# A graph network's first layer: four windows accumulated in one PSUM bank at register offsets, and a shorter first transfer of edge numbers

## The chip, the cores and the metric

The kernel runs on one core of one Trainium2 chip. The metric is device time in microseconds. A core has TensorE (PE; its weight loads are shown as PEld), VectorE (DVE), ScalarE (ACT), GpSimd (POOL), and SyncE (SP), which here only issues transfers. Each engine works through its own instruction queue, and semaphores order the engines among each other.

## The reference

There are 100,000 nodes with 32 features and 50,000 edges, sorted by target `dst`. Three rounds of mean aggregation come first; this text is about the first of them.

```python
edge_index = jnp.stack([src, dst])
x = _layernorm(x + _L0_gnn_ref(x, edge_index, 3))   # three rounds, below
x = _layernorm(x + _L1_gnn_ref(x, edge_index, edge_attr_16, ...))  # edge MLPs, sums both ways, node MLP

def _L0_gnn_ref(x, edge_index, num_layers):
    cnt = segment_sum(ones, dst, num_segments=N)
    denom = jnp.maximum(cnt, 1.0)[:, None]
    final = x * scale
    for _ in range(num_layers):
        summed = segment_sum(x[src], dst, num_segments=N)
        x = summed / denom
        final = final + x * scale
    return final
```

## The kernel before, in words

Everything that the change touches lies in `front()`, the part from the start to the end of the three rounds. The edges are cut into 98 chunks of 512 (`NCH`, `CE`), a chunk into 4 tiles of 128 (`U`). The nodes are 784 blocks of 128 (`NBLK`). `node_sums` keeps, for every block, 32 features per partition. As edges are sorted by target, the targets of one tile lie within a window of 4 blocks (`WB`), which begins at the tile's base, `base_row[tile]`.

**The numbering.** VectorE, TensorE and ScalarE first turn edge numbers into one-hot positions, weights and lists (lines 466 to 721). The result `list_ready` releases the layers. In this part VectorE also forms `rel_chunk`, the distance of each tile's base from the base of its chunk's first tile (line 633), and at the end a flag from several checks (`top`, `bads`), which chooses a short or a long way for what follows.

**The gathers.** GpSimd fetches the source rows of a chunk by four indirect transfers (line 435) into `ring`, which holds 65 chunks. For the first 5 chunks it takes the numbers from `first_ids`, a transfer of 2,560 numbers that ScalarE's queue issues first of all (line 1004), for later ones from `src_get`. It waits for `first_in` once, before chunk 0. SyncE copies each gathered chunk to memory (`keep`, line 940).

**The first layer**, chunk by chunk `n`, works in two sets of buffers (`n % 2`):

- ScalarE (`lane_hots`) makes one-hot lanes for three of the four tiles, three squares (line 1069) and one activation (line 1074), after the sums of chunk `n-2`. It also clears groups of 16 blocks of `node_sums` ahead of use (line 1092).
- VectorE (`products`) makes the fourth tile's lanes (line 733) and multiplies the gathered rows by their weights into `spread`, 4 tiles of 4 blocks of 32 columns (line 735).
- TensorE multiplies lanes and products: 4 fp32 matmuls of 128 columns, two instructions each, into four separate quarters of `bank[n % 2]` (line 902).
- VectorE (`adds`), after the products of chunk `n+1`, loads the four bases into registers (line 746), waits for the sums, and adds the four quarters to `node_sums` one after the other at the registers' offsets (line 753), each after the one before, as the windows may overlap.
- SyncE stores a group of 16 blocks to memory once enough chunks are added (line 981), and writes a group of zeros to another table behind it (line 983).

The second and third layer work on 2 tiles per chunk and already add one window of 11 blocks (`SPAN`) by 352 columns. GpSimd starts the second layer's gathers (line 453) when all stores of the first have landed.

The functions that the diff touches:

## Time and profile before

| what | value |
|---|---|
| median of 3 runs | 2458.87 us (2456.64 to 2467.71) |
| the profiled execution's own time | 2468.57 us |
| span of the profile | 2466.9 us |
| PE, DVE busy in the span | 1718.5 us, 1977.2 us |
| ACT, POOL busy in the span | 1253.6 us, 1759.4 us |

The span goes from the first to the last instruction that the profiler recorded; the execution's own time is 1.7 us longer. An engine's busy time is a mean over stages with different limits. In the rows, a line such as "L753" is the line of the kernel whose instruction it is; "x4" counts instructions that were merged into one row; the brackets at a row's end tell how long the engine had been idle before it, and whose work ended that.

### The profile page before, as it was taken

To read this page: it belongs to the slowest core of one execution; us is meant where nothing else is said; L and a number is where in the kernel's file an instruction comes from. 1 tells how busy PE (TensorE), PEld (TensorE's weight loads), DVE (VectorE), ACT (ScalarE), POOL (GpSimd) and SP (SyncE) were. 2 spreads that over 40 slices of the span, in tenths; PEclk is the share of its full clock that TensorE was granted. 3 is DMA by queue.
4 is the path that set the end of the run, shared out by engine and by line. 5 is a ranking of instruction groups with operands and counts; after the bars stand their busy time and mean duration, and the time that the engine had idled before them with its cause. 6 is when DMAs were issued, how large, how long until landed. Compare 5 with 4: busy or idle time off the path is not lost. (4 is left out here: it accounts for less than half of the span.)

```text
span 2466.9 us, 62157 instructions
## 1 busy us (share of the span) xinstructions
PE 1718.5 (70%) x18847; PEld 1272.1 (52%) x18847; DVE 1977.2 (80%) x6080; ACT 1253.6 (51%) x3021; POOL 1759.4 (71%) x1492
## 2 busy tenths in 40 slices
PE   0334457765666566665888887888888888658886
PEld 0223346654555455553555565555555555446664
DVE  2998988884555499997998888888988898748887
ACT  0769667773444366664444444444444444336654
POOL 6877777766777677764888888888888888843331
PEclk9999986776666666667979889889888889779998
DMA  2035224446989633335555555555555555457875
GB/s 54 10 89 146 53 70 141 138 137 156 211 203 210 150 115 107 115 105 116 100 98 94 93 94 95 96 96 95 95 95 93 93 94 93 55 138 190 201 187 120
DMA packets 553045, 286.13 MB, mean 116 GB/s; under 512 B 354304, under 2 KB 470888, under 8 KB 552912
## 3 DMA queue, kind: packets, MB, share of 16 engines
q1 hardware_dynamic: 351484, 236.05, 34.5%
q0 software_dynamic: 87808, 22.57, 12.8%
q10 hardware_dynamic: 113620, 26.05, 5.5%
q8 instruction: 46, 0.75, 0.1%
q14 instruction: 87, 0.71, 0.1%
HBM read 180.98 MB, written 103.48 MB: 115 GB/s over the span
## 5 line engine op out<-in xcount | busy, mean ns | idle before, releaser
L1738 POOL DMA_INDIRECT backward<-h_sums,h_put_src x392 | 637.6, 1627 | 137.4 <-issue 82.0
L435 POOL DMA_INDIRECT ring<-in_x_dram,src_get x308 | 325.0, 1055 | 93.9 <-issue 91.4
L895 PE MATMUL bank<-spread,lanes 128*128 128x256 f32 x392 | 208.9, 631 | 191.8 <-ACT lanes L1074 100.3
L1074 ACT ACTIVATE lanes<-off,one 128x256 f32<-128x256 f32 (+1 forms) x294 | 159.8, 544 | 219.2 <-PE bank L898 166.4
L1728 POOL DMA_INDIRECT h_y_src<-y_rows,get_c x196 | 208.5, 1064 | 82.1 <-issue 82.1
L753 DVE TENSOR_TENSOR node_sums<-node_sums,bank 128x128 f32 (+1 forms) x588 | 213.4, 363 | 66.8 <-PE bank L898 14.9
L453 POOL DMA_INDIRECT ring<-means,get_c x196 | 201.3, 1027 | 81.5 <-issue 59.5
L453 POOL DMA_INDIRECT late<-means,get_c x196 | 200.7, 1024 | 70.6 <-issue 48.2
L902 PE MATMUL bank<-spread,lanes 128*128 128x128 f32 x784 | 162.3, 373 | 68.5 <-DVE spread L735 45.9
L895 PEld LDWEIGHTS bank<-spread,lanes 128*128 128x128 f32 x392 | 88.4, 280 | 221.8 <-ACT lanes L1074 122.2
L2000 PE MATMUL bank<-h_unpack,h_s_part 128*32 128x512 bf16 x588 | 200.4, 494 | 0.0
L902 PEld LDWEIGHTS bank<-spread,lanes 128*128 128x128 f32 x784 | 141.9, 272 | 88.8 <-issue 45.9
L2007 PE MATMUL bank<-h_feat_t,w1e 128*128 128x512 f32 x196 | 123.1, 713 | 65.3 <-ACT h_feat_t L2078 64.7
L1613 PE MATMUL bank<-h_hi,h_hot 128*128 128x32 bf16 x1568 | 131.2, 180 | 49.8 <-DVE node_sums L1621 49.0
L1951 PEld LDWEIGHTS bank<-h_y_hi,h_pick 128*128 128x128 bf16 x1568 | 120.5, 97 | 80.5 <-issue 80.5
L735 DVE TENSOR_TENSOR spread<-ring,into_c 128x512 f32<-128x512 f32 x98 | 67.9, 693 | 116.3 <-DMA ring<-means,get_c 114.8
L1604 DVE TENSOR_SCALAR h_hot<-steps,hot_at 128x512 bf16<-128x512 f16 x392 | 157.2, 402 | 0.0
L2177 POOL COPY s_fb<-node_sums 128x512 f32 (+1 forms) x49 | 34.0, 694 | 167.2 <-PE bank L2204 158.5
L1613 PEld LDWEIGHTS bank<-h_hi,h_hot 128*128 128x128 bf16 x1568 | 121.6, 97 | 56.6 <-DVE node_sums L1621 52.9
L1951 PE MATMUL bank<-h_y_hi,h_pick 128*128 128x32 bf16 x1568 | 130.3, 179 | 26.0 <-DVE h_y_lo L1837 26.0
L1965 PE MATMUL bank<-w2e,h_hid 128*128 128x64 f32 x784 | 125.9, 312 | 19.4 <-ACT h_hid L2088 14.0
L1069 ACT ACTIVATE off<-lane_no,lane_c_at 128x128 f32<-128x128 f32 x392 | 135.0, 391 | 3.4
(312 smaller groups left out, 5979.4 us busy)
## 6 DMA issues: line engine op xcount, KB each, us to landing
means<-node_sums SPq DMA_DIRECT2D x98, 256.0 KB
backward<-zeros SPq DMA_DIRECT2D x98, 256.0 KB, 3.0
h_y_win<-y_lanes SPq DMA_DIRECT2D x392, 64.0 KB
h_rows<-src_padded SPq DMA_DIRECT2D x98, 256.0 KB
x_in<-means SPq DMA_DIRECT2D x49, 256.0 KB, 3.3
y_rows<-y_out SPq DMA_DIRECT2D x49, 256.0 KB
y_lanes<-y_out SPq DMA_DIRECT2D x49, 256.0 KB
h_at<-place_dram SPq DMA_DIRECT2D x98, 128.0 KB
```

The costliest lines, as they stand in the source:

```text
L435: pool.indirect_dma_start(ring[n % RING][:, u, :], None, x, bass.IndirectOffsetOnAxis((get[SRC][:, n, u:u + 1] if n >= FIRST else first_id ...
L453: pool.indirect_dma_start(row[:, j, :], None, means[k - 1], bass.IndirectOffsetOnAxis(get_c[:, CW * c + j:CW * c + j + 1].bitcast(U32), 0) ...
L753: v.tensor_tensor(out=o, in0=o, in1=bank[n % 2][:, u * w * D:(u + 1) * w * D].rearrange("p (m d) -> p m d", m=w), op=ALU.add).then_inc(add ...
L895: nc.tensor.matmul(bank[h][:, 0:w], lanes[h][:, 0, :], spread[h][:, 0:w], start=True, stop=False)
L902: ins = nc.tensor.matmul(bank[h][:, u * w:(u + 1) * w], lanes[h][:, u, :], spread[h][:, u * w:(u + 1) * w], start=True, stop=True)
L1074: nc.scalar.activation(lanes[h][:, 0:t, :], off[:, 0:t, :], ACT.Relu, bias=one[:, 0:1], scale=-1.0).then_inc(lanes_ready, 1)
L1604: return nc.vector.tensor_scalar(hot[:, u, :], steps[:, :], hot_at[:, bass.ds(c, 1), u:u + 1].squeeze(1), None, ALU.is_equal)
L1613: ins = nc.tensor.matmul(banks[u // 2][:, at:at + w], hot[:, u, m * P:(m + 1) * P], part[:, u, 0:w], start=(i == 0), stop=(i == len(parts) ...
L1728: pool.indirect_dma_start(y_src[n % AHEAD][:, j, :], None, means[2], bass.IndirectOffsetOnAxis(get_c[:, CW * n + j:CW * n + j + 1].bitcast ...
L1738: pool.indirect_dma_start(backward[u // 2], bass.IndirectOffsetOnAxis(ix_put[m % 2][:, u:u + 1].bitcast(U32), 0), sums[m % 2][:, u, 0:D], ...
L1951: ins = nc.tensor.matmul(y_bank[:, u * D:(u + 1) * D], pick[h][:, m, u * P:(u + 1) * P], part[:, u, m, :], start=(m == i == 0), stop=(m == ...
L2000: ins = nc.tensor.matmul(bank[h][3 * D:, :], part[:, a, :], unpack[h][:, a, :], start=(a == i == 0), stop=(a == CW - 1 and i == 2))
```

## The change

In the first layer TensorE now clears 416 columns of the bank by one bf16 matmul of zeros, loads from `far_row` the four distances of the tiles from the chunk's first base into registers, and accumulates the four products on the cleared columns at those offsets. VectorE then loads one base and adds 13 blocks (`REST` = 9 + 4), 416 columns, at once. VectorE makes `far_row` (the distance, held between 0 and 9) and its maximum in the numbering; a distance over 9 joins the flag that chooses the long way. `node_sums` grows by two blocks, and the semaphore `added` counts one per chunk in all layers. The transfer of the first edge numbers becomes two, one for chunk 0 and one for chunks 1 to 4, each with its own semaphore, and GpSimd waits for the second only before chunk 1.

```diff
+    FAR = 9
+    REST = FAR + WB
...
-        node_sums = sb("node_sums", [P, NBLK + SPAN, D])
+        node_sums = sb("node_sums", [P, NBLK + max(SPAN, REST), D])
...
+                far_row = tmp("far_row", [1, TILES], I32)
...
-                    return min((2 * U * c + SLACK + SPAN - 1) // GB, NG)
+                    return min((2 * U * c + SLACK + max(SPAN, REST) - 1) // GB, NG)
...
-                    return chunks + (k - 1) * NCH + U * NCH if k else U * chunks
+                    return k * NCH + chunks
...
-                        pool.wait_ge(first_in, 16)
                         for n in range(NCH):
+                            if n < 2:
+                                pool.wait_ge(first_in[n], 16)
...
+                        v.tensor_scalar(far_row[:, :], rel_chunk[0:1, :], 0.0, float(FAR), ALU.max, ALU.min)
+                        v.tensor_reduce(top[:, 4:5], rel_chunk, AX, ALU.max)
...
+                        v.tensor_scalar(bads[:, 4:5], top[:, 4:5], float(FAR), None, ALU.is_gt)
...
                         def adds(n):
                             k, c = divmod(n, NCH)
-                            t, w = (1, SPAN) if k else (U, WB)
+                            w = SPAN if k else REST
...
                             bases = nc.values_load_multi_w_load_instructions(
-                                base_row[0:1, c * U:c * U + t], engines=[nc.vector.engine], min_val=0, max_val=NBLK,
+                                base_row[0:1, c * U:c * U + 1], engines=[nc.vector.engine], min_val=0, max_val=NBLK,
...
                             dve.wait_ge(summed, n + 1)
-                            for u in range(t):
-                                hold(dve, added, added_by(k, c) + u)
-                                o = node_sums[:, bass.ds(bases[u], w), :]
-                                v.tensor_tensor(out=o, in0=o, in1=bank[n % 2][:, u * w * D:(u + 1) * w * D].rearrange(
-                                    "p (m d) -> p m d", m=w), op=ALU.add).then_inc(added, 1)
+                            hold(dve, added, n)
+                            o = node_sums[:, bass.ds(bases[0], w), :]
+                            v.tensor_tensor(out=o, in0=o, in1=bank[n % 2][:, 0:w * D].rearrange("p (m d) -> p m d", m=w),
+                                            op=ALU.add).then_inc(added, 1)
...
+                        no_lanes, no_rows = (zeros[:, 0:m // 2].bitcast(BF16) for m in (P, REST * D))
                         for n in range(3 * NCH):
...
-                                for u in range(t):
-                                    ins = nc.tensor.matmul(bank[h][:, u * w:(u + 1) * w], lanes[h][:, u, :],
-                                                           spread[h][:, u * w:(u + 1) * w], start=True, stop=True)
+                                far = nc.values_load_multi_w_load_instructions(
+                                    far_row[0:1, c * U:(c + 1) * U], engines=[nc.tensor.engine], min_val=0, max_val=FAR,
+                                    skip_runtime_bounds_check_because="the row is bounded to it")[1]
+                                nc.tensor.matmul(bank[h][:, 0:REST * D], no_lanes, no_rows, start=True, stop=False)
+                                for u in range(U):
+                                    ins = nc.tensor.matmul(bank[h][:, bass.ds(far[u] * D, w)], lanes[h][:, u, :],
+                                                           spread[h][:, u * w:(u + 1) * w], start=False, stop=(u == U - 1))
...
-                            act.dma_start(first_ids[:, :], src[0:FIRST * CE].rearrange("(t p) -> p t", p=P)
-                                          ).then_inc(first_in, 16)
+                            for i, (a, b) in enumerate(((0, 1), (1, FIRST))):
+                                act.dma_start(first_ids[:, a * U:b * U], src[a * CE:b * CE].rearrange("(t p) -> p t", p=P)
+                                              ).then_inc(first_in[i], 16)
```

## Rows read from the trace of the kernel before

**Rows 1.** Busy time by stretch, first layer; columns PE, PEld, DVE, ACT, POOL, clock, DMA.

```profile
340.00:559.00 219.00, 154.77 (x754) 135.10 (x754) 177.35 (x565) 169.70 (x424) 157.96 (x158) 0.72 0.44 137
```

**Rows 2.** Timeline of one chunk of the first layer: start, duration (us), instruction.

```profile
403.32 0.68 DVE L735 TENSOR_TENSOR spread<-ring,into 128x512 f32<-128x512 f32 x1
...
403.92 1.57 DVE L753 TENSOR_TENSOR node_sums<-node_sums,bank 128x128 f32 x4
404.10 2.05 PE L902 MATMUL bank<-spread,lanes 128*128 128x128 f32 x8 [0.33 <-issue]
```

**Rows 3.** Timeline, the layer's third and last chunks and the next layer's first.

```profile
337.97 0.69 DVE L735 TENSOR_TENSOR spread<-ring,into 128x512 f32<-128x512 f32 x1
...
541.26 1.13 PE L902 MATMUL bank<-spread,lanes 128*128 128x128 f32 x8 [0.24 <-issue]
...
545.10 0.94 POOL L435 DMA_INDIRECT ring<-in_x_dram,src_get  x1 [0.30 <-issue]
...
559.31 0.69 DVE L735 TENSOR_TENSOR spread<-ring,into 128x512 f32<-128x512 f32 x1
...
563.61 0.33 SPq L981 DMA_DIRECT2D means<-node_sums  x1
...
569.31 0.94 POOL L453 DMA_INDIRECT ring<-means,get_c  x1 [0.30 <-issue]
...
572.22 0.69 DVE L735 TENSOR_TENSOR spread<-ring,into_c 128x512 f32<-128x512 f32 x1 [8.64 <-DMA ring<-means,get_c]
```

**Rows 4.** The start: timeline of transfer and gathers, and the transfer's landing.

```profile
0.80 0.45 ACTq L1004 DMA_DIRECT2D first_ids<-in_src_dram  x1
...
18.50 1.18 POOL L435 DMA_INDIRECT ring<-in_x_dram,first_ids  x1 [11.48 <-DMA first_ids<-in_src_dram]
...
23.86 0.94 POOL L435 DMA_INDIRECT ring<-in_x_dram,first_ids  x1 [0.30 <-issue]
...
DMA to landing us min/median/max: 17.4/17.4/17.4
```

**Rows 5.** Timeline of GpSimd and VectorE around GpSimd's longest gather.

```profile
78.84 18.78 POOL L435 DMA_INDIRECT ring<-in_x_dram,src_get  x1 [0.30 <-issue]
...
78.66 22.00 DVE L593 TENSOR_TENSOR node_sums<-lane_no,node_sums 128x512 bf16<-128x512 f32 x36
```

**Rows 6.** Groups by line and shape: count, busy us, mean ns, idle before.

```profile
L902 PE MATMUL bank<-spread,lanes 128*128 128x128 f32 x784 | 162.3, 373 | 68.5 <-DVE spread L735 45.9 <-issue 16.1 <-ACT lanes L1074 5.3
...
L753 DVE TENSOR_TENSOR node_sums<-node_sums,bank 128x128 f32 x392 | 112.1, 286 | 46.9 <-ACT node_sums L1092 3.4 <-DVE node_sums L753 1.4 <-PE bank L902 0.5
...
L753 DVE TENSOR_TENSOR node_sums<-node_sums,bank 128x352 f32 x195 | 100.8, 517 | 19.6 <-PE bank L898 14.9 <-issue 0.6
...
L712 DVE TENSOR_REDUCE node_sums<-hot_at 128x1 f32<-128x392 f32 x1 | 0.6, 561 | 0.0
```

**Rows 7.** Register loads by line: count, duration ns min/median/max.

```profile
L746 DVEq TENSOR_LOAD <-base_row x294: 300/343/821, 332.5 to 1106.7; - x147
...
L2355 PEldq TENSOR_LOAD <-flag x1: 491/491/491, 1121.6 to 1121.6; - x1
```

**Rows 8.** Timeline of ScalarE where it waits for nobody.

```profile
336.06 0.98 ACT L1069 ACTIVATE off<-lane_no,lane_at 128x128 f32<-128x128 f32 x3
...
339.78 0.98 ACT L1069 ACTIVATE off<-lane_no,lane_at 128x128 f32<-128x128 f32 x3
```

**Rows 9.** Single lines of TensorE: count, duration ns min/median/max.

```profile
L902 PE MATMUL bank<-spread,lanes x784: 274/421/580, 334.0 to 561.6; 128*128 128x128 f32 x196
...
L2000 PE MATMUL bank<-h_unpack,h_s_part x588: 379/390/634, 1135.4 to 2135.8; 128*32 128x512 bf16 x196
...
L1951 PE MATMUL bank<-h_y_hi,h_pick x1568: 176/176/209, 1132.5 to 2129.6; 128*128 128x32 bf16 x196
```

**Rows 10.** TensorE alone by stretch; columns busy, granted clock, DMA share, GB/s.

```profile
375.00:380.00 5.00, 4.42 (x20) 0.50 0.45 147
505.00:510.00 5.00, 2.38 (x18) 1.00 0.42 128
```

More of the change, by code:

```diff
@@ L251, in carve @@
                     taken[0] += words
-                    assert taken[0] <= (NBLK + SPAN - SCRATCH) * D
+                    assert taken[0] <= (NBLK + max(SPAN, REST) - SCRATCH) * D
                     t = (t if dt == F32 else t.bitcast(dt))[0:shape[0], 0:n]
@@ L274, in front @@
                 order_bad, order_any = carve([NCH, 3]), carve([NCH, 1])
-                top, bads, bad = carve([P, 4]), carve([P, 4]), carve([P, 1])
+                top, bads, bad = carve([P, 5]), carve([P, 5]), carve([P, 1])
                 ones_col, trash_i = carve([P, 1]), carve([P, 1, 1], I32)
@@ L336, in front @@
                 pick_off, pick_too = fsem("pick_off"), fsem("pick_too")
-                first_in = fsem("first_in")
+                first_in = [fsem(f"first_in{i}") for i in range(2)]
                 slot_ready = fsem("slot_ready")
@@ L360, in group_of @@
                 def group_of(g):
-                    return node_sums[:, g * GB:min((g + 1) * GB, NBLK + SPAN), :]
+                    return node_sums[:, g * GB:min((g + 1) * GB, NBLK + max(SPAN, REST)), :]
                 def tiles_of(k):
@@ L886, in _ @@
                                          ).then_inc(counted, 1)
+                        no_lanes, no_rows = (zeros[:, 0:m // 2].bitcast(BF16) for m in (P, REST * D))
                         for n in range(3 * NCH):
-                            h, k = n % 2, n // NCH
+                            h, (k, c) = n % 2, divmod(n, NCH)
                             t, w = (CW, WC * D) if k else (U, WB * D)
@@ L1104, in _ @@
                             root(g)
-                        nc.scalar.copy(group_of(NG), zeros[:, 0:SPAN * D].rearrange("p (b d) -> p b d", d=D)
+                        nc.scalar.copy(group_of(NG), zeros[:, 0:max(SPAN, REST) * D].rearrange("p (b d) -> p b d", d=D)
                                        ).then_inc(cleared, 1)
```

## The prediction

> **What bounds the kernel now.** The first view is the table of the page: 2466.9 us on one core. The page's chain of waits reaches back only through the last stage, so it says nothing of the first layer, and I read that layer from timelines and groups. The view by stretches gives the layer as 340 to 559 us: VectorE busy 177.35 of 219 us, ScalarE 169.70, GpSimd 157.96, TensorE 154.77 [rows 1]. The timeline of single chunks shows who sets the pace. VectorE writes the products (0.68 us from 403.32), begins the four additions 0.08 us before that row ends (1.57 us from 403.92), and starts the next chunk when they are over. TensorE starts its eight instructions 0.10 us after the products end, having idled 0.33 us [rows 2]. So VectorE bounds the loop. From chunk 2 (337.97) to chunk 97 (559.31) there are 95 steps in 221.34 us, 2.33 us each [rows 3].
>
> The reader must also see the engine that feeds the layer. GpSimd issues its first gather at 18.50, after 11.48 us of waiting for the edge numbers, though its tables were done by 7.02 [rows 4]; one of its gathers lasts 18.78 us while VectorE runs through a row of 36 comparisons [rows 5]; and the last gather of the layer is issued at 545.10 and ends at 546.04 [rows 3]. In the next layer the second gather of a chunk ends at 570.25 and its product begins at 572.22 [rows 3], 1.97 us later. Chunk 97's product could therefore begin at 548.0 now. It begins at 559.31, so VectorE's pace costs 11.3 us against the feed, and the feed itself starts 11.5 us late.
>
> **The additions.** Four additions and the gaps between them are 1.57 us a chunk. One addition of 416 columns takes, from 0.286 us for 128 and 0.517 us for 352 columns [rows 6], 1.03 ns per column more: 0.583 us. VectorE loses 0.99 us a chunk and its own pace becomes 2.33 - 0.99 = 1.34 us. Its register load stays one instruction (0.343 us at the median, a third of the 294 with four values [rows 7]) and lies beside the products, since the additions start without a gap [rows 2].
>
> **ScalarE is late next.** Unhindered it goes from one chunk's squares at 336.06 to those two chunks later at 339.78 [rows 8], 1.86 us a chunk with its share of the clearing copies. The wider windows move one copy a chunk earlier in half of the chunks and add none: no price, since ScalarE has 49 of 219 us to spare in this layer [rows 1]. The last clearing copy grows from 352 to 416 columns, less than 0.1 us on an engine with time to spare.
>
> **TensorE gains work.** First the clearing matmul of 416 bf16 columns. A bf16 matmul of 512 columns takes 0.390 us at the median, one of 32 columns 0.176 [rows 9]; the slope, 0.45 ns, times 416 gives 0.19 us. Eight fp32 instructions take 1.13 us in some chunks [rows 3] and 2.05 in others [rows 2], which are the two granted levels (1.00 and 0.50 in stretches of each [rows 10]); at the lower I double the clearing to 0.37. So TensorE needs 1.32 us a chunk at 2.4 GHz and 2.42 at 1.2.
>
> Then the load of four registers. No row shows one in this layer on TensorE. Bounds: 0.30 us, the least of VectorE's loads, and 0.49 us, TensorE's own load of the flag [rows 7]; I take 0.49, the same engine's. It stands behind the three waits, ahead of everything TensorE issues for the chunk, so only VectorE and ScalarE wait for it through the sums. While TensorE is still busy with the chunk before, it is hidden. When chunk n-1 is done, VectorE needs 0.05 + 0.58 for the addition and 0.84 for lanes and products of n+1 (2.33 - 1.57, and the 0.08 by which the rows overlap), then comes a wake-up of 0.10 and the load of 0.49: 2.06 us, under the 2.42 of chunk n at the lower clock. At the higher the loop over two chunks is 2.06 + 1.32 = 3.38 us, 1.69 each, under ScalarE's 1.86. If the cover is gone, it costs 0.49 a chunk. The register offsets of the matmuls themselves are bounded by nothing and by the gap between VectorE's additions, which have such offsets and a wait each: (1.57 - 4 x 0.286) / 3 = 0.14 us [rows 2, 6], 0.57 us a chunk for four tiles. I take nothing: those additions wait for one another and the matmuls of a chunk don't; the bound stays for the rivals.
>
> So a chunk takes 1.86 us at the higher level and 2.42 at the lower. The mean of TensorE's rows is 0.373 us [rows 6] between 0.274 (fastest) and 0.421 (median, low level) [rows 9]: 67% of the chunks run low today. At the lower level TensorE is busy 4.42 of 5 us, at the higher 2.38 of 5, so more than half of the time it stands idle before the grant falls [rows 10]. The new loop leaves 0.5 of 1.86 us idle instead of 1.2 of 2.33, and nearly none at the low level, so I take a third of the chunks low: 0.67 x 1.86 + 0.33 x 2.42 = 2.04 us. The two ends are 1.86 and 2.42.
>
> The Trainium skill, "TensorE: Matmul & The Clock Gate", section "Why this matters for your kernels", asks for a TensorE kept busy without gaps to stay at full clock. By that rule the share at the low level goes to zero and the pace to 1.86; the trace bears out its direction, with the fall coming after the idler stretches.
>
> **The front.** Two operations on 392 columns (a clamp on one partition, and a maximum whose like takes 0.561 us [rows 6]) and two tiny ones come on VectorE ahead of the layer; bounded by nothing and 1.1 us, twice the maximum, I take 0.9, as VectorE is what the look-up waits for there. With the load, the clearing and the shorter addition, chunk 2's product moves from 337.97 to about 338.7. Chunk 97 follows at 338.7 + 95 x 2.04 = 532.5.
>
> **The first numbers.** Chunk 0's 512 numbers are a fifth of the transfer, which landed 17.4 us after its issue [rows 4]: about 0.8 + 3.5 = 4.3. GpSimd can then gather from 7.1 and waits for the second transfer where it now waits for the one. Four gathers (18.50 to 23.86, 5.36 us) move ahead of that wait. The rest lands when everything does now, put off by what the gathers add to the transfers under way; how much no row shows. Ends are 0 and 5.36; I take 5.0, near the upper one, as four rows of gathers are little beside 2,048 single numbers. The 18.78 us row starts 0.18 us after VectorE's run and ends before it [rows 5], so it belongs to VectorE's time, and GpSimd enters it four gathers ahead. On its queue nothing else is passed; on ScalarE's the weights' transfers move back by one issue (0.45 us [rows 4]), long before their use.
>
> So the last gather ends at 541.04 and chunk 97's product can begin at 543.0. That is later than 532.5: the feed decides, and 559.31 - 543.0 = 16.3 us are gained. Behind it stood 4.30 us to the store at 563.61 [rows 3]; after the change 0.69 + 0.15 + 0.49 + (1.32 to 2.42) + 0.05 + 0.58 = 3.3 to 4.4, some 0.4 less in the middle. The sync queue's stores wait for the same sums by a new count, and its copy of chunk 97's rows needs the landing at 543, so it isn't late. The next layer's gathers wait for those stores, and everything after them moves with them.
>
> **Sum.** 16.7 us. The profiled execution took 2468.57 us and would take 2451.9; it lies 9.7 above the median of 2458.87, from which the same gain gives 2442.2. A half per cent, 12.3 us, is about what a measurement of this kernel can tell from no change.
>
> **The rivals.** *The transfer gains nothing* (the second one lands late, or the long gather takes it back): the product begins at 548.0, gain 11.7, 2447.2. For it: the transfer's way over 17.4 us shows no cause; against it: the 11.48 us of GpSimd's idleness.
>
> *The clock stays as it is*, 67% low: pace 2.235, chunk 97 at 338.7 + 212.3 = 551.0, gain 8.7, 2450.2. For it: a stretch 88% busy is at the lower level today [rows 10]. It decides from a pace of 2.15 on, 52% low.
>
> *Slower: the load isn't hidden.* If TensorE takes it up only after its earlier matmuls, the low chunk becomes 2.91 and the high one 1.86 (1.32 + 0.49 is less). At 67% low the pace is 2.56, chunk 97 at 582, loss 22, 2481; with the offsets' 0.57 too it is 3.12 (3.48 and 2.38) and 2534. It decides where the pace passes (559.31 - 338.7) / 95 = 2.32. For it: no row of TensorE shows a load beside matmuls; against it: VectorE's loads lie beside its work. The Trainium skill, "Runtime: NRT & Kernel Launch", section "Instruction fetch mechanics", puts such a load near 0.2 us per register; four would be an estimated 0.8, and this rival's pace 2.86, 2509 us. VectorE's loads of 0.343 at the median, four values among them, speak against it [rows 7].
>
> *Not done as said*: a tile more than nine blocks past its chunk's first would send the kernel down its long way; in the inputs as drawn the largest distance is 7.
>
> **How the numbers follow.** Forecast 0.60, transfer lost 0.12, clock unchanged 0.14, slower 0.10, and 0.04 for smaller mixtures, halved between the last two signs. Faster by over 0.5% is the forecast alone, 0.60; within 0.5% are the transfer, the clock and half of the mixtures, 0.28; slower 0.12. The range runs from 2437 (the whole 5.36, the shortest way to the store, and some 0.2% of scatter) to 2454 (past the clock rival), and leaves out the slower cases and a little of the others.
>
> **What would show it.** Products of the last chunks waiting for gathers and beginning near 543; TensorE's rows at about 1.86 us spacing over most of the layer; the first gather near 7, the fifth near 19, and the last ending near 541; one addition of 0.58 us a chunk. It is wrong if a gap of half a microsecond stands ahead of each clearing matmul with VectorE and ScalarE waiting for the sums, or if the fifth gather begins after 20.

## The result and the profile after

The changed kernel takes 2434.6 us at the median (2426.4 to 2439.3, four runs), the kernel before 2459.5 in the same comparison: a ratio of 0.9887, with an interval of 0.986 to 0.9913. By that ratio it is 27.8 us less (21.4 to 34.4); the two medians by themselves differ by 24.9. The forecast was 16.7 us less; its sign held, its size did not. The profiled execution has a span of 2437.1 us, 29.8 us under the one before.

The trace after is read in the order of the prediction. First the start, by the timeline (start, duration in us, instruction, idle time before it and what ended it).

```profile
0.80 0.99 ACTq L1016 DMA_DIRECT2D first_ids<-in_src_dram  x2
...
7.77 1.18 POOL L439 DMA_INDIRECT ring<-in_x_dram,first_ids  x1 [0.75 <-DMA first_ids<-in_src_dram]
...
18.81 0.94 POOL L439 DMA_INDIRECT ring<-in_x_dram,first_ids  x1 [6.10 <-DMA first_ids<-in_src_dram]
...
79.93 18.78 POOL L439 DMA_INDIRECT ring<-in_x_dram,src_get  x1 [0.30 <-issue]
```

The first gather moved from 18.50 to 7.77 and the fifth from 23.86 to 18.81 [rows 4]: 5.05 us gained. The long gather is as long as before [rows 5].

Then one chunk in the middle of the layer, and TensorE's granted clock by stretch (columns PE, PEld, DVE, ACT, POOL, clock, DMA share, GB/s).

```profile
408.26 0.99 ACT L1081 ACTIVATE off<-lane_no,lane_at 128x128 f32<-128x128 f32 x3
...
408.80 0.68 DVE L742 TENSOR_TENSOR spread<-ring,into 128x512 f32<-128x512 f32 x1
...
408.86 0.34 PE L911 MATMUL bank<-zeros 128*128 128x416 bf16 x1 [0.90 <-ACT lanes L1086]
...
409.03 1.10 PE L913 MATMUL bank<-spread,lanes 128*128 128x128 f32 x8
409.28 0.61 ACT L1086 ACTIVATE lanes<-off,one 128x384 f32<-128x384 f32 x1
...
409.80 0.60 ACT L1104 COPY node_sums<-zeros 128x512 f32<-128x512 f32 x1
...
410.28 0.59 DVE L759 TENSOR_TENSOR node_sums<-node_sums,bank 128x416 f32 x1 [0.79 <-PE bank L913]
...
410.31 0.98 ACT L1081 ACTIVATE off<-lane_no,lane_at 128x128 f32<-128x128 f32 x3
```

```profile
340.00:380.00 40.00, 29.11 (x197) 23.84 (x197) 30.26 (x66) 38.78 (x98) 30.55 (x32) 1.00 0.50 157
...
460.00:500.00 40.00, 27.80 (x193) 22.82 (x194) 29.80 (x67) 38.96 (x99) 30.55 (x32) 1.00 0.49 155
500.00:540.00 40.00, 16.71 (x79) 14.08 (x78) 12.12 (x26) 16.79 (x43) 27.07 (x29) 0.57 0.36 107
```

ScalarE goes from one instruction to the next, busy 39 of 40 us, while VectorE now waits 0.79 us for the sums that it used to be late for, and the clearing matmul waited for ScalarE's lanes. 64 chunks, from the product at 339.22 to that at 456.97, take 1.84 us each. The eight matmuls of a chunk have the length of the full clock (1.1 us) from the layer's fourth chunk on, and the grant stays at 1.00 until the loop has caught up with the gathers, near 500; then TensorE stands idle for 2 to 4 us a chunk and the grant falls. Last, the end of the layer.

```profile
534.66 0.94 POOL L439 DMA_INDIRECT ring<-in_x_dram,src_get  x1 [0.31 <-issue]
538.74 0.29 DVE L740 TENSOR_SCALAR lanes<-steps,lane_at 128x128 f32<-128x128 f16 x1 [5.22 <-DMA ring<-in_x_dram,src_get]
538.94 0.68 DVE L742 TENSOR_TENSOR spread<-ring,into 128x512 f32<-128x512 f32 x1
...
542.47 0.59 DVE L759 TENSOR_TENSOR node_sums<-node_sums,bank 128x416 f32 x1 [2.35 <-PE bank L913]
...
547.53 0.95 POOL L457 DMA_INDIRECT ring<-means,get_c  x1 [11.92 <-DMA means<-node_sums]
...
1072.94 0.94 POOL L457 DMA_INDIRECT late<-means,get_c  x1 [0.31 <-issue]
```

The two rows of the kernel before that answer to the last two, the second layer's first gather and the third layer's last:

```profile
568.06 0.94 POOL L453 DMA_INDIRECT ring<-means,get_c  x1 [22.02 <-DMA means<-node_sums]
...
1099.14 0.94 POOL L453 DMA_INDIRECT late<-means,get_c  x1 [0.30 <-issue]
```

The last chunk waits for its gather, as forecast. But the last gather is issued at 534.66 instead of 545.10 [rows 3]: 10.4 us earlier, of which the start explains 5.05. The next layer's first gather moved from 568.06 to 547.53, so the first layer gives 20.5 us. From there to the last gather of the third layer it is 525.4 us after and 531.1 before, in layers whose work the change left as it was: another 5.7 us. The remaining 3.6 of the 29.8 fall behind the three layers.

**Where the gathers' 5 us come from.** The timeline of products and gathers, first of the kernel before, then of the changed one:

```profile
460.11 0.94 POOL L435 DMA_INDIRECT ring<-in_x_dram,src_get  x1 [0.30 <-issue]
...
461.32 0.69 DVE L735 TENSOR_TENSOR spread<-y_out,into 128x512 f32<-128x512 f32 x1
461.36 1.46 POOL L435 DMA_INDIRECT ring<-in_x_dram,src_get  x1 [0.30 <-issue]
```

```profile
408.10 0.59 DVE L759 TENSOR_TENSOR node_sums<-node_sums,bank 128x416 f32 x1
...
408.52 0.94 POOL L439 DMA_INDIRECT ring<-in_x_dram,src_get  x1 [0.30 <-issue]
...
410.98 0.69 DVE L742 TENSOR_TENSOR spread<-ring,into 128x512 f32<-128x512 f32 x1
411.02 1.46 POOL L439 DMA_INDIRECT ring<-in_x_dram,src_get  x1 [0.30 <-issue]
...
412.44 0.69 DVE L742 TENSOR_TENSOR spread<-ring,into 128x512 f32<-128x512 f32 x1
...
412.79 1.15 POOL L439 DMA_INDIRECT ring<-in_x_dram,src_get  x1 [0.30 <-issue]
```

A gather that begins under a product ends 0.81 us after the product (462.82 against 462.01; 412.48 against 411.67; 413.94 against 413.13), or after its own 0.94 us where that is later. The order of the two starts decides: in the first layer of both kernels, gathers that began from 0.03 us behind a product's start on waited for its end, and those that began 0.02 us behind it, with it or up to 0.1 us ahead of it took 0.94 to 1.00 us. One that begins under the addition is not touched (408.52 under the addition of 408.10). The product's operands both lie in SBUF, one of the addition's in PSUM. Over all gathers from 335 to 550 us: before, 19 were held and took 8.7 us more than 0.944 each; after, 13 were held and took 4.2 us more; all others together are within 0.2 us of 0.944 each. So 4.5 us of the layer's gathers went with the holds. It isn't that fewer gathers meet a product: 34 began under one after, 25 before. But after, 20 of these 34 began in the product's last fifth, where nothing is lost; before, 5 of the 25. Three gathers take 3 x 1.245 = 3.74 us and two chunks now 3.68, before 4.66; that the two rhythms now nearly keep step, and that this puts the starts there, is argued from these numbers.

The Trainium skill, "SBUF — State Buffer", section "SBUF: two separate sides", says that VectorE and GpSimd share a pair of SBUF ports, which whichever instruction starts first holds to its end; a VectorE operation with two SBUF inputs counts among them only against a GpSimd instruction that reads SBUF. The rows above agree: the gather reads its row numbers from `src_get`, which lies in SBUF, and the order of the starts decides. Which of the gather's accesses waits, no run shows; and the gather of 18.78 us [rows 5] was held through some thirty comparisons in a row, not through one. The prediction had read the hold off that gather alone and had not looked for it in the layer's loop.

### The profile page after: what moved, and what is told of

Read it like the earlier page. It is cut to its first block and busy times, and to the rows that moved or that the text cites. A ratio compares the mean times of both kernels' runs of the same rounds, so it can differ in the third digit from the quotient of the medians.

```text
span 2437.1 us, 62259 instructions
## 1 busy us (share of the span) xinstructions
PE 1706.4 (70%) x18945; PEld 1249.9 (51%) x18945; DVE 1922.7 (79%) x5789; ACT 1255.3 (52%) x3021; POOL 1747.9 (72%) x1492
## 3 DMA queue, kind: packets, MB, share of 16 engines
q1 hardware_dynamic: 351484, 236.05, 34.4%
## 5 line engine op out<-in xcount | busy, mean ns | idle before, releaser
L439 POOL DMA_INDIRECT ring<-in_x_dram,src_get x308 | 318.8, 1035 | 93.9 <-issue 90.5
L902 PE MATMUL bank<-spread,lanes 128*128 128x256 f32 x392 | 214.5, 646 | 173.0 <-ACT lanes L1086 107.8
L759 DVE TENSOR_TENSOR node_sums<-node_sums,bank 128x352 f32 (+1 forms) x294 | 158.7, 540 | 62.2 <-PE bank L913 45.2
L902 PEld LDWEIGHTS bank<-spread,lanes 128*128 128x128 f32 x392 | 89.7, 285 | 206.6 <-ACT lanes L1086 135.8
L1977 PEld LDWEIGHTS bank<-w2e,h_hid 128*128 128x128 f32 x784 | 110.2, 217 | 51.2 <-ACT h_hid L2100 49.9
L903 PEld LDWEIGHTS bank<-spread,lanes 128*128 128x128 f32 x392 | 120.3, 307 | 30.2
```

Of the source, the lines that this page charges most:

```text
L439: pool.indirect_dma_start(ring[n % RING][:, u, :], None, x, bass.IndirectOffsetOnAxis((get[SRC][:, n, u:u + 1] if n >= FIRST else first_id ...
L759: v.tensor_tensor(out=o, in0=o, in1=bank[n % 2][:, 0:w * D].rearrange("p (m d) -> p m d", m=w), op=ALU.add).then_inc(added, 1)
L902: nc.tensor.matmul(bank[h][:, 0:w], lanes[h][:, 0, :], spread[h][:, 0:w], start=True, stop=False)
L1977: ins = nc.tensor.matmul(o, hid[h][:, u * P:(u + 1) * P], w2e[:, :], start=False, stop=(u == U - 1))
```

## The experiments

### Each half alone

`split_only` is the kernel before with the two transfers, `accumulate_only` the changed kernel with one. The edit of the first, beside the transfer's own lines, which stand in the change:

```diff
-                        pool.wait_ge(first_in, 16)
                         for n in range(NCH):
+                            if n < 2:
+                                pool.wait_ge(first_in[n], 16)
```

> The kernel before with the two transfers of the first edge numbers and nothing else of the change. Collision theory (a gather that GpSimd begins just behind the start of a VectorE multiplication of two SBUF operands cannot go on until that multiplication ends, and ends 0.81 us after it): the loop keeps its 2.33 us a chunk and its phase against the gathers, so gathers of over 1.3 us still come every 9 to 12 us; the last gather ends near 541 (5.05 us earlier than 546.04, nothing more), the last chunk's product still begins near 559, and the time is that of the kernel before (2459.5 us, ratio 1.000), up to 6 us less if the 5.7 us which the second and third layer lost in the changed kernel are chance. Rival (the split itself shortened the later gathers): the last gather ends near 536; the time is the same, as VectorE's pace decides.

> The changed kernel with the first edge numbers in one transfer again. Collision theory: first gather at 18.5, but in the layer few gathers of over 1.3 us; the last one ends near 542 (546.04 less 4), the last product begins near 545, and the time is 5 us above the changed kernel: 2439.6 us, ratio 0.992. Rival (the split shortened the gathers): the last gather ends at 546, product near 549, 2444 us, ratio 0.994. By the recorded sum without the transfer it was 2447.

The last gather of the first layer, first of `split_only`, then of `accumulate_only`, there with the next layer's first:

```profile
539.89 1.35 POOL L436 DMA_INDIRECT ring<-in_x_dram,src_get  x1 [0.30 <-issue]
```

```profile
542.01 0.94 POOL L438 DMA_INDIRECT ring<-in_x_dram,src_get  x1 [0.30 <-issue]
554.94 0.94 POOL L456 DMA_INDIRECT ring<-means,get_c  x1 [11.99 <-DMA means<-node_sums]
```

`split_only`: 2461.0 us, ratio 0.9993 (0.9978 to 1.0009). The last gather ends at 541.2, as the collision theory had it, with 20 gathers of over 1.3 us behind 332 us (19 in the kernel before, 7 in the changed one); the last product begins at 558.5. The start's 5 us are worth nothing while VectorE sets the pace. `accumulate_only`: 2446.0 us, ratio 0.9915 (0.9887 to 0.9944); first gather at 18.77, last one at 542.01, last product at 546.36, next layer from 554.94. So the accumulation alone ends the first layer 13.1 us earlier (568.06 to 554.94), 3.1 of them through shorter gathers (last end at 542.95 for 546.04), and the transfer brings 7.4 on top (to 547.53). In the feed the two halves do not simply add up: 4.8 us (541.24 for 546.04) and 3.1 are 7.9, and the changed kernel's last gather ends 10.4 us earlier; with one transfer 17 gathers of the layer were held, with two 13. The time does not choose between the two theories: the median lies nearer to the rival's 2444 than to the expected 2439.6, the ratio nearer to the expected 0.992. The trace does, with the last gather's end at 542.95 (expected 542, rival 546).

### Pauses in the run of comparisons

```diff
                             hold(dve, marked, c - HOTS + 1)
+                            if alone_under(c) % 2 == 0:
+                                hold(dve, dst_hot_ready, alone_under(c))
                             v.tensor_tensor(out=dst_hot[c % HOTS], ...
```

> The changed kernel, with VectorE waiting for its own latest comparison after every second one of the run beside which one gather took 18.78 us. Collision theory: such a pause lets the gather go on; no gather there takes over 2.5 us, GpSimd is some 17 us ahead afterwards, the last gather of the layer ends near 519, the last product begins near 522, and the time falls by 17 us to about 2418 (ratio 0.983). Rival (the gather waits for its own transfer or its queue, not for VectorE): it stays at 18.8 us and the time at 2434.6 or a little above.

```profile
79.48 44.57 DVE L599 TENSOR_TENSOR node_sums<-lane_no,node_sums 128x512 bf16<-128x512 f32 x64
...
79.66 1.92 POOL L439 DMA_INDIRECT ring<-in_x_dram,src_get  x1 [0.31 <-issue]
...
81.89 1.02 POOL L439 DMA_INDIRECT ring<-in_x_dram,src_get  x1 [0.30 <-issue]
83.21 1.10 POOL L439 DMA_INDIRECT ring<-in_x_dram,src_get  x1 [0.30 <-issue]
```

The gather of 18.78 us takes 1.92, and those behind it 1.02 to 1.10: VectorE had held it. The last gather is issued at 520.18 and the next layer begins at 533.56, 14.0 us earlier than in the changed kernel; the pauses cost VectorE 3.4 us (the operation behind the run begins at 131.32 instead of 127.91). The median is 2428.4 us, ratio 0.9866 (0.9843 to 0.9889): by the ratios 5 us under the changed kernel, where 17 were expected. The trace shows the 14 us plainly, but it is of the fastest execution (2410.8 us; the other three took 2424.6 to 2433.0). The later stages scatter by as much as is missing (below), and this comparison doesn't settle where the rest went.

### A third transfer

```diff
-                            for i, (a, b) in enumerate(((0, 1), (1, FIRST))):
+                            for i, (a, b) in enumerate(((0, 1), (1, 2), (2, FIRST))):
...
-                            if n < 2:
+                            if n < 3:
                                 pool.wait_ge(first_in[n], 16)
```

> The changed kernel with the first edge numbers in three transfers: chunk 0, chunk 1, chunks 2 to 4. If a transfer's numbers land at about 3.3 us a chunk (four fifths of them took 11 us more than the first fifth), chunk 1's are there by 11 and its gathers fill most of the 6.10 us in which GpSimd now waits; the last transfer lands when it does now, near 18.7. The feed gains 5 us, the last gather ends near 530.6 and the time is 2429.6 us (ratio 0.988). Rival (a further transfer puts off the others, or the long gather takes the lead back): the same 2434.6 us.

The fifth gather is issued at 12.87 without a wait, the last at 530.40, and the next layer begins at 543.18: 4.35 us earlier, of the 5 expected. The median is 2434.5, ratio 0.9875 (0.9853 to 0.9896), the same as the changed kernel: 4 us are inside what these runs can tell apart, and in this profile the second layer took 2.8 us longer.

### The later layers' weights in PSUM

```diff
+                            if n == NCH:
+                                weights_to_psum()
                             products(n)
...
+                        def into_p(c):
+                            at = c % CB * CW * WC
+                            return bank[4 + c // CB][:, at:at + CW * WC].rearrange("p (t w) -> p t w", w=WC)
...
-                            t, w, weights = (CW, WC, into_c) if k else (U, WB, into)
+                            t, w = (CW, WC) if k else (U, WB)
+                            weights = into_p(c) if k else into[:, c * t:(c + 1) * t, :]
...
-                                            in1=weights[:, c * t:(c + 1) * t, :].unsqueeze(3).broadcast_to([P, t, w, D]),
+                                            in1=weights.unsqueeze(3).broadcast_to([P, t, w, D]),
```

`weights_to_psum` copies `into_c` to banks 4 to 7, 32 chunks (`CB`) to a bank, by four copies.

> The changed kernel with the weights of the second and third layer copied into PSUM banks at the start of the second layer, so that VectorE's product there has one operand in PSUM; a copy of some 2 us in VectorE's wait for the first gathers. Collision theory (a product of two SBUF operands stops the gather that begins under it; one with a PSUM operand does not): the gathers of both layers take 0.944 us each, their 1.3 to 1.46 us rows are gone (now 12.7 and 13.7 us above 0.944 in all), the layers take 244 to 247 us from first to last gather instead of 256.6 and 257.5, and the time falls by some 22 us to about 2413 (ratio 0.981). Rival (the long gathers come from the transfers under way, or from any VectorE work): nothing changes, 2434.6 us.

GpSimd's groups by line, of the changed kernel, and with the weights in PSUM (count, busy us, mean ns, idle before):

```profile
L457 POOL DMA_INDIRECT late<-means,get_c x196 | 199.0, 1015 | 69.9 <-issue 47.6 <-DVE spread L742 11.9 <-DMA means<-node_sums 10.4
L457 POOL DMA_INDIRECT ring<-means,get_c x196 | 198.0, 1010 | 71.4 <-issue 59.5 <-DMA means<-node_sums 11.9
```

```profile
L457 POOL DMA_INDIRECT late<-means,get_c x196 | 190.0, 969 | 70.2 <-issue 57.1 <-DMA means<-node_sums 10.7 <-DVE spread L756 2.4
L457 POOL DMA_INDIRECT ring<-means,get_c x196 | 187.3, 956 | 71.3 <-issue 59.5 <-DMA means<-node_sums 11.9
```

With one operand in PSUM the product stops no gather: some 90 gathers of the two layers began under a product, at least 0.13 us ahead of its end, and none of them took over 0.95 us. The two rows are still 7.3 us above 392 x 0.944; nearly all of it falls to gathers that began under other VectorE operations, such as `y_out<-z,inv` with both operands in SBUF. From the second layer's first gather to the third's last it is 505.7 us instead of 525.4. The time is 2419.7 us, ratio 0.9848 (0.982 to 0.9875): by the ratios 10 us under the changed kernel, where 22 were expected. Traces of the new loop take 512.6 to 529.7 us there (below), so a part of the 19.7 us in the trace can be scatter.

With that edit the question behind the 5.7 us of the later layers can be put: is it a property of the change, or of the meetings?

> The kernel before with the later layers' weights in PSUM and nothing of the change; the next run is the changed kernel with the same edit. Theory C (what the changed kernel gained behind the first layer is a chance of the meetings of products and gathers there): with the meetings gone in both, the second and third layer take the same time in both, some 506 us from the first gather of the one to the last of the other (531 in the kernel before), and this kernel stays behind the next by the first layer's 20.5 us alone: ratio of this one near 0.990 to 0.993. Rival (something else in the change speeds up the later layers): they stay 5 us longer here, and the two kernels differ by 26 to 28 us.

> The changed kernel with the later layers' weights in PSUM, a second time, beside the kernel before with the same edit. Theory C: 20.5 us less than that one, with later layers of the same length (506 us); ratio to the kernel before near 0.983. Rival: 26 to 28 us less.

The second layer's first gather and the third layer's last, of `before_psum`, then of `psum_again`:

```profile
566.91 0.95 POOL L453 DMA_INDIRECT ring<-means,get_c  x1 [21.13 <-DMA means<-node_sums]
...
1071.42 0.94 POOL L453 DMA_INDIRECT late<-means,get_c  x1 [0.30 <-issue]
```

```profile
548.96 0.95 POOL L457 DMA_INDIRECT ring<-means,get_c  x1 [12.18 <-DMA means<-node_sums]
...
1055.90 1.28 POOL L457 DMA_INDIRECT late<-means,get_c  x1 [0.30 <-issue]
```

2439.7 us (ratio 0.9913, 0.989 to 0.9937) and 2425.6 us (0.9851, 0.9825 to 0.9876). The two later layers took 504.5 and 506.9 us, the same within 2.4; the first layer's end differs by 17.95 us (566.91 and 548.96), the medians by 14.1. With the holds by products gone, the changed kernel's lead is the first layer's and no more, and 26 to 28 us, the rival's, it is not: the ratios differ by 0.0062, 15 us, and their intervals taken together leave some 7 to 24. So the 5.7 us lay in the meetings of gathers and products; in the two traces without the edit the gathers of these layers took 5.0 us less after than before. Whether they are a lasting gain is less clear: the three traces with the loop of before and no PSUM weights show 530.5 to 532.2 us there, the six with the new loop 512.6 to 529.7, so it leans to a gain; what sets the phase there was not tried.

### TensorE's register load

> The changed kernel with TensorE loading the four distances twice for each chunk, the second load behind the first. Theory (hidden: ScalarE's 1.86 us a chunk decides the pace, and the load lies in TensorE's slack): TensorE's clearing matmul begins about 0.33 us later behind ScalarE's lanes, the pace stays at 1.86 us, the last product begins where it does in the changed kernel (538.9), and the time stays at 2434.6 us. Rival (the load is on the path of the pace): 2.2 us a chunk, the last product at 339.2 + 95 x 2.2 = 548, and the time is about 9 us above the changed kernel's.

The values of the first of the two loads were not used, and the trace shows one load a chunk as before, so this is a second sample of the changed kernel, and the expectation was not tested. It serves to show the scatter: the next layer begins at 547.49 (547.53), but the third layer takes 248.8 us from first to last gather (257.5), and the stretch from GpSimd's last indirect store (line 1750 of the changed kernel) to the end 306.3 us (298.9), at a median of 2430.3.

```diff
-                                far = nc.values_load_multi_w_load_instructions(far_row[0:1, c * U:(c + 1) * U], ...)[1]
+                                far = [f for i in range(2) for f in nc.values_load_multi_w_load_instructions(
+                                    far_row[0:1, c * U + 2 * i:c * U + 2 * i + 2], ...)[1]]
```

> The changed kernel with TensorE loading the four distances by two loads of two values each (in the run before this one, meant to load twice, the trace shows one load a chunk, 98 in all, so that run is a second sample of the changed kernel). Theory (the load lies in TensorE's slack, ScalarE sets the pace): 196 loads of about 0.3 us, the clearing matmul begins about 0.3 us later behind ScalarE's lanes than the 0.40 us of the changed kernel, the pace stays at 1.84 us a chunk, the last product at 538.9, and the time is the changed kernel's, 2430 to 2435 us. Rival (the load is on the path of the pace): 2.14 us a chunk, the last product at 339.2 + 95 x 2.14 = 542.5, 4 us more.

The loads' line (count, ns min/median/max), first of the changed kernel, then of this one, and the timeline of ScalarE in its layer:

```profile
L908 PEldq TENSOR_LOAD <-far_row x98: 327/335/660, 335.6 to 539.7; - x98
```

```profile
L908 PEldq TENSOR_LOAD <-far_row x196: 530/539/1277, 335.7 to 588.2; - x196
```

```profile
407.87 0.61 ACT L1086 ACTIVATE lanes<-off,one 128x384 f32<-128x384 f32 x1 [0.98 <-PE bank L913]
...
413.15 0.62 ACT L1086 ACTIVATE lanes<-off,one 128x384 f32<-128x384 f32 x1 [1.60 <-PE bank L913]
```

The kernel becomes slower than the one before: 2493.5 us, ratio 1.012 (1.0074 to 1.0166). Neither expectation came out: chunks take (586.58 - 340.15) / 95 = 2.59 us, ScalarE now waits for the sums, and the clock is granted at 0.67 to 0.84 in stretches of 40 us.

The medians of the two rows hide that the loads come in two kinds, in turn. Here are the loads of two neighbouring chunks, a row to a chunk: of the changed kernel, with the matmuls beside the first of them, and then of this one.

```profile
L908 PEldq TENSOR_LOAD <-far_row x1: 332/332/332, 406.2 to 406.2; - x1
L908 PEldq TENSOR_LOAD <-far_row x1: 537/537/537, 408.3 to 408.3; - x1
```

```profile
405.37 1.10 PE L913 MATMUL bank<-spread,lanes 128*128 128x128 f32 x8
```

```profile
L908 PEldq TENSOR_LOAD <-far_row x2: 533/534/534, 401.3 to 401.9; - x2
L908 PEldq TENSOR_LOAD <-far_row x2: 633/898/1163, 403.6 to 404.9; - x2
```

In the changed kernel the load of every second chunk takes 0.33 us and lies beside the matmuls of the chunk before, here those that run to 406.47; the other's takes about 0.60 (0.50 to 0.66) and begins when ScalarE's lanes are ready, with TensorE idle. The mean is 0.45 us. VectorE's own register load runs beside 36 of the 43 slow ones and beside 3 of the 55 fast ones; that it is what slows them was not tried. From 500 us on, where the loop waits for gathers, every load takes 0.33. With two loads the chunks take 1.07 and about 1.85 us in turn, 1.43 in the mean.

The prediction's loop over two chunks, with 1.85 in the place of 0.49, gives (0.05 + 0.58 + 0.84 + 0.10 + 1.85 + 1.32) / 2 = 2.37 us at the higher level and 2.92 at the lower, and the measured 2.59 lies between. With the changed kernel's loads it gives 1.61 and 1.75 us at the higher level. So the load was never free: ScalarE's 1.84 covers it by about 0.1 us in one half of the chunks and 0.2 in the other, by this estimate.

### Work for the clock

On the kernel before, ahead of each chunk's matmuls of the first layer:

```diff
+                                nc.tensor.matmul(bank[2][:, 0:416], zeros[:, 0:P // 2].bitcast(BF16),
+                                                 zeros[:, 0:208].bitcast(BF16), start=True, stop=True)
```

> The kernel before with a matmul of zeros by 416 bf16 columns into a PSUM bank that nobody reads, ahead of each chunk's matmuls of the first layer. Theory A (the clearing matmul's work is what holds TensorE's clock): granted clock 1.00 through the layer at the old pace of 2.33 us, where the kernel before shows 0.64 to 0.83. Theory B (the shorter idle time of the faster loop holds it): it still falls to 0.5 in many stretches. VectorE sets the pace by either, so the time is that of the kernel before, 2460 us.

The view by stretches, of this kernel:

```profile
380.00:420.00 40.00, 22.96 (x158) 20.13 (x159) 32.17 (x104) 32.05 (x81) 30.71 (x31) 0.96 0.44 137
...
460.00:500.00 40.00, 23.77 (x153) 20.79 (x153) 32.51 (x105) 31.13 (x78) 30.79 (x31) 0.91 0.48 147
```

The kernel before has 0.71 and 0.70 granted in these two stretches. The added matmul raises that to 0.96 and 0.91 at the old pace of 2.32 us: most of the way, and not all. With the clearing matmul and a slower loop, `two_loads` shows 0.83 and 0.84. In stretches of 5 us from 340 to 545, 28 of 41 are at 1.00 and none is under 0.66; of the kernel before 3 are at 1.00 and 9 at 0.50. So theory B's fall to 0.5 is gone, and theory A's 1.00 throughout was not reached: the matmul's work does most of it at this pace, and how it and the pace share in the full grant of the changed kernel stays open. The one execution took 2469.1 us, inside the scatter of the kernel before; a single one says no more of the time.

### All three together

> The changed kernel with the pauses in the run of comparisons, three transfers of the first edge numbers, and the later layers' weights in PSUM. Collision theory, from the runs of the parts: the last gather of the first layer ends near 517, the loop (start 3.6 us later, 1.86 us a chunk) has its last product near 521 to 523, and the second and third layer take 245 us each: 16 us and 23 us below the changed kernel, 2395 to 2400 us (ratio 0.974). Rival (only the pauses and the transfers act): about 2423 us.

2397.3 us (2395.2 to 2405.7), ratio 0.9758 (0.9727 to 0.9789): by the ratios 32 us under the changed kernel, 33 under its second sample (2430.3), which ran in the same comparison, and the fastest of the kernels run. The collision theory's 2395 to 2400 came out. Its last gather is issued at 516.71 and the last product begins at 520.75, the next layer at 528.65, and the later layers take 505.9 us.

## Why the prediction was right and wrong

**Held.** VectorE bounded the loop, and the accumulation moves the bound to ScalarE, whose 1.86 us was measured as 1.84. The addition of 416 columns takes 0.59 us (0.583). The first transfer gives 5.05 us (5.0), the long gather stays, and the feed decides the end of the layer, with the last product waiting for its gather. The sign of being wrong did not show: some 0.9 us of idle time stand ahead of every second clearing matmul, but ScalarE's lanes end them, and ScalarE itself goes on without a wait. Two sizes were off without effect: the first numbers were there for a gather at 7.77, not 7.1, and chunk 2's product came 1.25 us later than before (339.22 against 337.97), forecast 0.7.

**Held, in part as said.** The load was put at 0.49 us and called hidden by TensorE's own work, or else under ScalarE's pace. It takes 0.33 us in one half of the chunks, where it does lie beside the matmuls before it, and about 0.60 in the other, where TensorE is idle and only ScalarE's pace covers it, by about 0.1 us by the same working. So the condition of the rival "slower: the load isn't hidden", that a load begins only after the earlier matmuls, does not hold; but `two_loads` shows the rest of it: with a mean of 1.43 us of loads for 0.45, ScalarE waits for the sums and the kernel is slower than before. The Trainium skill, "Runtime: NRT & Kernel Launch", section "Instruction fetch mechanics", gives about 0.2 us per register for a register load. The page means loads from HBM around a launch, and these read a row in SBUF. The trace has 0.33 to 0.66 us for four, and no less than 0.53 for two, so the figure, and the 0.8 us that the prediction worked out from it, do not carry over.

**The clock.** A third of the chunks were to run at the lower level; none did between the first three chunks and the point where the loop had caught up, so the pace is 1.84 and not 2.04. This changed nothing in the sum, as the feed decides: at 1.84 the loop would have reached chunk 97 at 339.2 + 95 x 1.84 = 514. That the sum survived a wrong share of low chunks is luck. The Trainium skill's rule on a TensorE kept busy ("TensorE: Matmul & The Clock Gate", section "Why this matters for your kernels") had the pace at 1.86. The pace agrees with it, but TensorE was not without gaps: it was busy 29.1 of 40 us, with idle stretches of up to 1.13 us between 345 and 495. In the kernel before they were up to 1.28 us, and its grant went between 0.50 and 1.00, so this pair does not show that the gaps decide.

**The step that failed** is the sentence "So the last gather ends at 541.04 and chunk 97's product can begin at 543.0". It moved the feed by the first transfer alone and took every gather to be as long as before. The last one ended at 535.60: 5.4 us earlier still. Within the layer 4.5 us less were lost to products that hold a gather. `split_only` and `accumulate_only` separate the two: 541.2 with the transfer and the old loop, 542.95 with the new loop and the old transfer (4.8 and 3.1 us), and the rest comes only with both. That the holds come from the two SBUF operands is shown by runs in the numbering and in the later layers; in the first layer no run took them away, and the rows alone carry it. A second error hid part of the first: the product began 3.3 us behind the last gather's end, where the prediction took 1.97 from the next layer. First layer: 20.5 us in place of 16.7.

**The same step, further on.** "Everything after them moves with them" took the later layers as of fixed length. They are bound by gathers too, and meet products there. The profiled executions differ by 5.7 us in them, and `before_psum` and `psum_again` show that the difference goes with the meetings. Together that is 26.2 us of the 29.8 by which the two profiled spans differ; what is left lies in stages that scatter by some 8 us between executions of the same code.

**The range** reached down to 2437 with the transfer's whole 5.36 us, the shortest way to the store and some scatter; 2434.6 lies below it. It had no term for gathers that get shorter, though rows 5 showed a gather that VectorE had held for 18 us.

## What to carry to other kernels

When an engine that issues indirect gathers feeds a loop, lay its gathers beside the VectorE instructions of that loop and look at when the long ones begin: a new pace changes when the gathers begin against those instructions, and here that was worth 3 to 5 us in the first layer, as much as the shorter first transfer. An operand in PSUM, or a pause in a long run of VectorE instructions, takes the hold away. And an operation that costs nothing should be given with its margin: here a load stood, by the estimate above, 0.1 us from being the bound.

## What the runs showed that was not expected

- A gather that begins under a product of two SBUF operands ends 0.81 to 0.83 us after it, and one that begins with the product or just ahead of it is hardly held; with one operand in PSUM some 90 gathers under products cost nothing.
- One register load of four values on TensorE takes 0.33 us in every second chunk of the loop and about 0.60 in the others; two loads of two values take 1.07 and about 1.85 us together, in turn.
- The same code of the third layer took from 245.4 us (`pauses`) to 259.3 (the kernel before) between its first and last gather. Some 46 gathers began under a product in either, but 36 of them were held in the longer one and 2 in the shorter.
